# The second expert layer on packed blocks of the chosen rows

**Profiler page.** How to read it: one execution, slowest core, us unless ns; L and a number is a source line. 1 busy time by engine, 2 the same in 40 slices (tenths; PEclk the granted TensorE clock), 3 DMA queues, 4 the chain that set the end, 5 groups by cost and what they waited for, 6 DMA issues and landing times.

```text
span 677.4 us, 11254 instructions
## 1 busy us (share of the span) xinstructions
PE 502.2 (74%) x3970; PEld 389.7 (58%) x3970; DVE 512.1 (76%) x913; ACT 316.2 (47%) x627; POOL 389.5 (58%) x264
## 2 busy tenths in 40 slices
PE   5769999999999520994141148675778999999996
PEld 3437888767787420794021136564565677777774
DVE  3798999888999470595446799999757477887776
ACT  3605556665777250563043966642135344444431
POOL 3795776776999045067012568686306375666653
PEclk9888999999999555698565555565558899999999
DMA  9906000000000201601725101111000000000001
GB/s 332 312 1 182 1 0 1 1 0 1 0 1 15 111 22 56 192 17 35 262 61 31 37 22 34 33 34 37 20 3 0 0 1 0 1 0 1 1 0 32
DMA packets 48538, 32.09 MB, mean 47 GB/s; under 512 B 23928, under 2 KB 40013, under 8 KB 48094
## 3 DMA queue, kind: packets, MB, share of 16 engines
q1 hardware_dynamic: 47054, 28.76, 14.7%
q0 software_dynamic: 1280, 1.83, 0.8%
q10 hardware_dynamic: 144, 0.72, 0.3%
HBM read 25.55 MB, written 6.41 MB: 47 GB/s over the span
## 4 chain that ended last, share of the span: by engine, by line
PE 50%; DVE 28%; issue 8%; POOL 4%; ACT 4%; DMA 4%; SPq 0%; POOLq 0%; DVEq 0%; ACTq 0%
PE ps L1546 13%; PE ps L1547 12%; PE ps L1548 12%; DVE att L1313 5%; DVE ps L1325 4%; DVE mx L962 4%; PE ps L1575 2%; POOL chosen_rows L543 2%; POOL steps L627 1%; PE ps L1529 1%; DVE hh L1161 1%; DVE ps L1331 1%; PE ps L1728 1%; PE ps L1685 1%; ACT hat L803 1%
## 5 line engine op out<-in xcount | busy, mean ns | idle before, releaser
L599 POOL TENSOR_TENSOR pTl<-pT,pTh 128x512 fp32r<-128x512 f32 (+1 forms) x102 | 130.7, 1295 | 38.4 <-ACT pTh L715 23.3
L530 POOL TENSOR_TENSOR hl<-hraw,hh 128x512 fp32r<-128x512 f32 x48 | 67.9, 1415 | 62.6 <-DVE hh L1161 62.6
L714 ACT ACTIVATE pT<-ps 128x512 f32<-128x512 f32 (+1 forms) x102 | 61.3, 601 | 59.2 <-DVE ps L1022 56.1
L897 ACT ACTIVATE sg<-ps,late 128x512 f32<-128x512 f32 x64 | 43.9, 688 | 75.2 <-PE ps L1548 75.2
L1513 DVE SCALAR_TENSOR_TENSOR hraw<-ps,late,sg 128x512 f32<-128x512 f32 x64 | 47.8, 746 | 38.0 <-ACT sg L897 38.0
L627 POOL TENSOR_TENSOR steps<-hat,aseg 128x2080 f32<-128x2080 f32 x15 | 69.0, 4606 | 6.3 <-DVE att L1313 5.7
L1034 DVE TENSOR_TENSOR ps<-ps,pT 128x512 f32<-128x512 f32 x100 | 69.0, 690 | 0.4
L962 DVE TENSOR_REDUCE mx<-ps 128x1 f32<-128x512 f32 (+2 forms) x64 | 60.6, 971 | 10.8 <-PE ps L1575 10.7
L506 POOL TENSOR_TENSOR wsplit<-w,wsplit 128x512 fp32r<-128x512 f32 x24 | 31.8, 1341 | 54.5 <-ACT wsplit L727 29.9
L715 ACT ACTIVATE pTh<-ps 128x512 fp32r<-128x512 f32 (+1 forms) x102 | 61.1, 599 | 0.0
L1022 DVE TENSOR_TENSOR ps<-ps,nmB 128x512 f32<-128x512 f32 x76 | 52.8, 695 | 9.7 <-PE ps L1548 6.4
(11 more groups left out here) (256 smaller groups left out, 1288.3 us busy)
## 6 DMA issues: line engine op xcount, KB each, us to landing
w<-in_w SPq DMA_DIRECT2D x3, 2048.0 KB, 8.4
vwin<-window_values SPq DMA_DIRECT2D x128, 26.0 KB
ctxT<-in_ctxT SPq DMA_DIRECT2D x3, 1024.0 KB, 9.8
chosen_rows<-blank SPq DMA_DIRECT2D x1, 1440.0 KB, 6.6
xg<-chosen_rows SPq DMA_DIRECT2D x8, 144.0 KB, 2.2
expert_rows<-blank SPq DMA_DIRECT2D x1, 1024.0 KB, 9.5
late<-in_late SPq DMA_DIRECT2D x1, 957.0 KB, 11.1
early<-in_early ACTq DMA_DIRECT2D x1, 705.5 KB, 6.1
```

The costliest lines, as they stand in the source:

```text
L530: pool.tensor_tensor(hl[:, n % 2, c, :], hraw[:, c, :], hh[:, n % 2, c, :].bitcast(F32), ALU.subtract).then_inc(s_hlp, 1)
L599: pool.tensor_tensor(pTl[0:n, j % NPB, :], pT[0:n, j % NPB, :], pTh[0:n, j % NPB, :].bitcast(F32), ALU.subtract).then_inc(s_pl, 1)
L714: act.activation(pT[0:n, j % NPB, :], ps[0:n, j % 3, :], ACT.Exp).then_inc(s_p, 1)
```

**Timings so far.**

- median of 3 runs: 677.33 us (673.71 to 677.95)
- profiled execution: its time, its span: 679.41 us, 677.4 us
- mean granted TensorE clock: 0.806 of full
- busy, whole span: PE 502.2 (74%), DVE 512.1 (76%), ACT 316.2 (47%), POOL 389.5 (58%)
- 500 to 677 us, the dense second expert layer: PE 163.5, DVE 130.9, ACT 70.2, POOL 97.6; granted clock 0.95
- 460 to 500 us, the end of the second attention: PE 25.7, DVE 31.2, ACT 8.2, POOL 15.6; granted clock 0.50

**Computes.**

```python
x = x + attention0(ctx, layernorm(x))                     # 6404 keys
x = x + experts0(layernorm(x))                            # gelu, capacity 320 per expert
x = x + sampled_attention1(ctx, layernorm(x), mask)       # 16 heads, 5 points each
x = x + experts1(layernorm(x))

def experts1(x, Wr, br, W1, b1, W2, b2, W3, b3):          # E, D, DFF = 8, 128, 512
    logits = x @ Wr + br
    pr, idx = top_k(logits, 2)
    cw = softmax(pr) scattered to the experts idx         # 1024 x 8, two nonzero per row
    y = 0
    for e in range(8):
        h = silu(x @ W1[e] + b1[e]) * (x @ W2[e] + b2[e])
        y = y + (h @ W3[e] + b3[e]) * cw[:, e:e + 1]
    return y                                              # no capacity: every chosen row counts
```

**Patch.** The dense loop of the second expert layer is replaced. For each token its two chosen experts are ranked; each expert's rows are laid out in whole blocks of 128 slots, 23 blocks at most (2 x 1024 / 128 + 8 - 1), and the program always runs 23. New small matmuls (`block_totals`) and VectorE steps work out how many blocks each expert has, each row's slot, and each block's expert. 16 indirect DMAs write the rows with gate and target to a table, four DMAs read it back as 23 blocks. All of the weights are split ahead of the loop (24 copies on ScalarE, 24 subtractions on VectorE), where before they were split expert by expert. Per block TensorE transposes the rows, multiplies with the rows stationary and the weights moving (the expert's weights picked by a value that TensorE loaded into a register), transposes the hidden activations (4), and does 8 down matmuls whose moving side holds high and low parts of W3 side by side (256 columns). Biases are added by matmuls with a selecting column as the stationary side. Gated rows go out by one indirect DMA per block; a DMA reads the two results of each token back, and VectorE adds them to x. The transposes at the end and the matmuls that spread the gates are gone.

```diff
+NB = 2 * T // P + E - 1
+ROW1 = D + 2
+XG_CUT = [0, 2, 8, 15, NB]
...
-w1_1 = sb("w1_1", [P, E, F])
-w2_1, w3_1 = w1_0, w2_0
+with ExitStack() as whole:
+    w1_1 = whole.enter_context(nc.sbuf_tensor("w1_1", [P, E, F], F32))
+w1_1l = sb("w1_1l", [P, E, F], F32R)
+w2_1, w2_1l, w3_1 = w1_0, w1_0l, w2_0
...
+    w1s, w2s = se("w1s", [P, E, F], F32R), se("w2s", [P, E, F], F32R)
+    w3s = se("w3s", [P, E, FC, 2, D], F32R)
+    xg1 = se("xg1", [P, NB, ROW1])
+    yrow1 = se("yrow1", [P, NB, D])
...
+    sp.dma_start(xtab1.rearrange("(c p) w -> p c w", p=P),
+                 blank[:, E - 1:E - 1 + ROW1].unsqueeze(1).to_broadcast([P, NB, ROW1])).then_inc(s_init, 16)
...
+    sp.wait_ge(s_sent, 16 * 4 * TT)
+    for k in range(len(XG_CUT) - 1):
+        a, b = XG_CUT[k:k + 2]
+        if k >= 1:
+            sp.wait_ge(in_x1, 16 * k)
+        sp.dma_start(xg1[:, a:b, :], xtab1[a * P:b * P, :].rearrange("(c p) w -> p c w", p=P)).then_inc(in_x1, 16)
+    sp.wait_ge(s_ysent, 16 * (E * NSC + NB))
+    sp.dma_start(ypair1[:].rearrange("p a i d -> p (a i) d"), ytab1.rearrange("(c p) d -> p c d", p=P)).then_inc(in_y, 16)
...
@@ gpsimd @@
+    def send_blocks():
+        pool.wait_ge(s_xn, 4 * TT)
+        pool.wait_ge(s_gate, 2)
+        pool.wait_ge(s_row1, 1)
+        pool.wait_ge(s_slot, 2)
+        for i in range(TT):
+            for r in range(2):
+                pool.indirect_dma_start(out=xtab1, out_offset=bass.IndirectOffsetOnAxis(slot1[:, r, i:i + 1], 0),
+                                        in_=rows1[:, r, i, :], in_offset=None, bounds_check=NB * P - 1,
+                                        oob_is_err=False).then_inc(s_sent, 16)
+    def send_block_results(j):
+        pool.wait_ge(s_yg1, j + 1)
+        pool.indirect_dma_start(out=ytab1, out_offset=bass.IndirectOffsetOnAxis(
+            xg1[:, j, D + 1:D + 2].bitcast(U32), 0), in_=yrow1[:, j, :], in_offset=None,
+            bounds_check=2 * T - 1, oob_is_err=False).then_inc(s_ysent, 16)
...
-        low_weights(0, UPS)
-        low_weights(0, DOWN)
+        split_biases()
...
-    experts_lows()
+    send_blocks()
+    for j in range(NB):
+        send_block_results(j)
...
-    high_weights(0, UPS)
-    high_weights(0, DOWN)
...
@@ scalar @@
+    act.copy(rows1[:, 1, :, 0:D], rows1[:, 0, :, 0:D]).then_inc(s_row1, 1)
     gating(1)
+    for m, (w, high, _low) in enumerate(SPLIT1):
+        act.wait_ge(in_w1[m], 16)
+        for e in range(E):
+            act.copy(high[:, e, :], w[:, e, :]).then_inc(s_wh, 1)
+    act.wait_ge(in_w1[2], 16)
+    for e in range(E):
+        act.copy(w3s[:, e, :, 0, :], w3_1[:, e, :, :]).then_inc(s_wh, 1)
+    def high_x(j):
+        act.wait_ge(s_x1T, j + 1)
+        if j >= 3:
+            act.wait_ge(s_up1, 2 * (j - 2))
+        act.copy(x1h[:, j % 3, :], ps[:, 7, 0:P]).then_inc(s_x1h, 1)
+    def silu(j):
+        act.wait_ge(s_up1, 2 * j + 1)
+        if j >= 2:
+            act.wait_ge(s_h1, j - 1)
+        act.activation(sg[:, j % 2, :], ps[:, j % 2 * 2, :], ACT.Silu).then_inc(s_act1, 1)
+    def high_hidden(j):
+        act.wait_ge(s_hT, j + 1)
+        if j >= 2:
+            act.wait_ge(s_dn1, j - 1)
+        act.copy(hh[:, j % 2, :], ps[:, 4 + j % 2, :]).then_inc(s_hh1, 1)
+    def gate_lows(j):
+        act.wait_ge(s_dn1, j + 1)
+        if j >= 2:
+            act.wait_ge(s_yg1, j - 1)
+        act.activation(y1[:, j % 2, :], ps[:, 6, D:2 * D], ACT.Copy, scale=xg1[:, j, D:D + 1]).then_inc(s_y1, 1)
+    high_x(0)
+    for j in range(NB + 3):
+        if 3 <= j:
+            gate_lows(j - 3)
+        if j + 1 < NB:
+            high_x(j + 1)
+        if j < NB:
+            silu(j)
+        if 1 <= j <= NB:
+            high_hidden(j - 1)
...
@@ vector @@
+    def block_slots():
+        dve.wait_ge(s_tot, 1)
+        link(dve.tensor_scalar(nblk[:], ps[:, 5, 0:E], 1.0 / P, 0.5 - 0.5 / P, ALU.mult, ALU.add))
+        link(dve.tensor_scalar(nblk[:], nblk[:], MAGIC, MAGIC, ALU.add, ALU.subtract))
+        link(dve.tensor_tensor(tri[:], la("up_to_e").rearrange("p (e f) -> p e f", e=E),
+                               nblk[:].unsqueeze(1).to_broadcast([P, E, E]), ALU.mult))
+        link(dve.tensor_reduce(upto_[:], tri[:], X, ALU.add))
+        link(dve.tensor_tensor(before_[:], upto_[:], nblk[:], ALU.subtract))
+        dve.wait_ge(s_cum, 2)
+        cum = ps[:, 7, 0:TT * E].rearrange("p (i e) -> p i e", i=TT)
+        link(dve.scalar_tensor_tensor(out=cumx1[:], in0=before_[:].unsqueeze(1).to_broadcast([P, TT, E]),
+                                      scalar=float(P), in1=cum, op0=ALU.mult, op1=ALU.add))
+        dve.tensor_tensor(lg[:], cumx1[:], oh1[:], ALU.mult)
+        link(dve.tensor_tensor(lg2[:], cumx1[:], oh2[:], ALU.mult))
+        dve.tensor_reduce(slotf1[:, 0, :], lg[:], X, ALU.add)
+        link(dve.tensor_reduce(slotf1[:, 1, :], lg2[:], X, ALU.add))
+        dve.tensor_scalar(slot1[:], slotf1[:], -1.0, None, ALU.add).then_inc(s_slot, 1)
+    def experts_of_blocks():
+        link(dve.tensor_tensor(is_past[:], upto_[:].unsqueeze(1).to_broadcast([P, NB, E]),
+                               la("block").unsqueeze(2).to_broadcast([P, NB, E]), ALU.is_le))
+        link(dve.tensor_reduce(of_block[:], is_past[:], X, ALU.add))
+        dve.tensor_scalar(eid[:], of_block[0:1, :], float(E - 1), None, ALU.min).then_inc(s_eid, 1)
+        dve.tensor_scalar(sel[:], of_block[0:2 * E, :], float(E - 1), la("expert_of_row")[0:2 * E, :], ALU.min,
+                          ALU.is_equal).then_inc(s_sel, 1)
+    def split_weights():
+        for m, (w, high, low) in enumerate(SPLIT1):
+            for e in range(E):
+                dve.wait_ge(s_wh, (2 + m) * E + e + 1)
+                dve.tensor_tensor(low[:, e, :], w[:, e, :], high[:, e, :].bitcast(F32), ALU.subtract).then_inc(s_wl, 1)
+        for e in range(E):
+            dve.wait_ge(s_wh, 4 * E + e + 1)
+            dve.tensor_tensor(w3s[:, e, :, 1, :], w3_1[:, e, :, :], w3s[:, e, :, 0, :].bitcast(F32),
+                              ALU.subtract).then_inc(s_wl, 1)
+    def low_x(j):
+        dve.wait_ge(s_x1h, j + 1)
+        dve.tensor_tensor(x1l[:, j % 3, :], ps[:, 7, 0:P], x1h[:, j % 3, :].bitcast(F32),
+                          ALU.subtract).then_inc(s_x1l, 1)
+    def hidden(j):
+        dve.wait_ge(s_up1, 2 * j + 2)
+        dve.wait_ge(s_act1, j + 1)
+        if j >= 2:
+            dve.wait_ge(s_hT, j - 1)
+        dve.tensor_tensor(h1[:, j % 2, :], ps[:, j % 2 * 2 + 1, :], sg[:, j % 2, :], ALU.mult).then_inc(s_h1, 1)
+    def low_hidden(j):
+        dve.wait_ge(s_hh1, j + 1)
+        dve.tensor_tensor(hl[:, j % 2, :], ps[:, 4 + j % 2, :], hh[:, j % 2, :].bitcast(F32),
+                          ALU.subtract).then_inc(s_hl1, 1)
+    def gated_block(j):
+        dve.wait_ge(s_y1, j + 1)
+        dve.scalar_tensor_tensor(out=yrow1[:, j, :], in0=ps[:, 6, 0:D], scalar=xg1[:, j, D:D + 1],
+                                 in1=y1[:, j % 2, :], op0=ALU.mult, op1=ALU.add).then_inc(s_yg1, 1)
...
+    layernorm(3, xres, TT, rows1[:, 0, :, :])
     route(1)
+    experts_of_blocks()
+    split_weights()
+    low_x(0)
+    for j in range(NB + 3):
+        if 3 <= j:
+            gated_block(j - 3)
+        if j + 1 < NB:
+            low_x(j + 1)
+        if j < NB:
+            hidden(j)
+        if 1 <= j <= NB:
+            low_hidden(j - 1)
+    dve.wait_ge(in_y, 32)
+    for h in range(NH):
+        ts = slice(NTH * h, NTH * (h + 1))
+        link(dve.tensor_tensor(xres[:, ts, :], xres[:, ts, :], ypair1[:, 0, ts, :], ALU.add))
+        dve.tensor_tensor(xres[:, ts, :], xres[:, ts, :], ypair1[:, 1, ts, :], ALU.add).then_inc(s_x, 1)
...
@@ tensor @@
+    def block_totals():
+        pe.wait_ge(s_oh, 2)
+        for i in range(TT):
+            last = pe.matmul(ps[:, 5, 0:E], la("ones"), tmp8[:, i, :], start=(i == 0), stop=(i == TT - 1))
+        last.then_inc(s_tot, 1)
...
+    def turn_x(j):
+        pe.wait_ge(in_x1, 16 * ([j < b for b in XG_CUT[1:]].index(True) + 1))
+        if j >= 1:
+            pe.wait_ge(s_x1l, j)
+        pe.transpose(ps[:, 7, 0:P], xg1[:, j, 0:D], ea("ident")).then_inc(s_x1T, 1)
+    def up_block(j, e):
+        pe.wait_ge(s_x1h, j + 1)
+        pe.wait_ge(s_x1l, j + 1)
+        if j >= 2:
+            pe.wait_ge(s_h1, j - 1)
+        xh, xl = x1h[:, j % 3, :], x1l[:, j % 3, :]
+        for m, (_w, high, low) in enumerate(SPLIT1):
+            dst = ps[:, j % 2 * 2 + m, :]
+            pe.matmul(dst, sel[:, j:j + 1].to_broadcast([2 * E, P]), bsplit[:, m * F:(m + 1) * F], start=True, stop=False)
+            three(dst, xh, xl, high[:, e, :], low[:, e, :], False, True).then_inc(s_up1, 1)
+    def turn_hidden(j):
+        pe.wait_ge(s_h1, j + 1)
+        if j >= 2:
+            pe.wait_ge(s_hl1, j - 1)
+        for c in range(FC):
+            last = pe.transpose(ps[:, 4 + j % 2, c * P:(c + 1) * P], h1[:, j % 2, c * P:(c + 1) * P], ea("ident"))
+        last.then_inc(s_hT, 1)
+    def down_block(j, e):
+        pe.wait_ge(s_hh1, j + 1)
```

(188 more changed lines are left out.)

121 lines of the change are left out of this document (32 added, 89 removed).

**After the run.** Run time went up by 1.6%.

The kernel takes 687.16 us (median of 4 runs, 684.7 to 688.5) where the one before takes 676.56 in the same session: a ratio of 1.0158, 95% interval 1.0113 to 1.0203. It is slower by about 10.6 us; the forecast was 665 us, range 652 to 684, faster by over 1% with a chance of 0.66.

What follows compares the result with a forecast made beforehand. The prediction took TensorE to bound the second expert layer, before and in the new loop. Loop start at 543, plus 107 us for loop, half clock and drain, plus a 14.5 us tail, gave about 665 us, range 652 to 684.

Steps and rivals of the forecast that it cites:

- the price of the biases: In the new loop, per block: bias and waits together put at 0.4 us, beside the matmul and transpose terms.
- The sum of 4.3: In the new loop: one block's matmuls, five transposes, bias and waits take about 4.3 us, 99 us for 23 blocks.
- should fit under the writes: Ahead of the loop: 24 weight copies, 24 subtractions and loading 23 registers should be hidden under the 16 indirect writes.
- the chain to the first rows: From second routing maximum to first transposed rows: 33.8 us as in the first layer; loop starts near 543.
- The allowance for half clock: At the loop's start and end: about 8 us added for a start at half clock and for the drain.
- The named danger: In the loop: register addresses stall TensorE or 256-column loads don't hide; block 5.3 us, total about 688; slower-by-over-1% chance 0.15.
- The tail: After the last indirect write: 8.4 us to the sum, four additions of 0.7, store 2.9, about 14.5 in all.
- TensorE as the limit of the loop: In the loop: about 4.3 us per block on TensorE against under 2 us on VectorE or ScalarE.

**Why the prediction was wrong.**

- **The main cause of the slowdown: 16-row matmuls between 128-row ones.** The new loop adds the biases by three matmuls per block whose two sides have 16 rows, among 19 matmuls and transposes of 128 rows. With the same three matmuls widened to 128 rows of mostly zeros, and nothing else changed but the zeroing, the kernel took 656.12 us instead of 687.16, and 0.97 of the kernel before instead of 1.016. The block took 3.43 us instead of 4.54; without the bias matmuls it took 2.87. So their own work costs 0.56 us per block and the changes of shape 1.11, over 23 blocks 25.5 us; the remaining 5.6 of the 31.1 us between the spans (684.7 and 653.6) lie mostly in the clock, which rose within 6 us of the loop's start instead of after 19 (0.8 us lie ahead of the loop). That few rows alone are the reason does not fit the kernel before: there one 8-row matmul behind another in a run started 0.23 us after it, the usual distance, though this rests on one pair at full clock. The Trainium skill, page "TensorEngine Tiling (Array Packing)", section Key Properties, says that "Changing tiling mode (not just tile) drains the TensorE". The distances fit a drain, with 0.33 us ahead of a 16-row matmul and 0.43 behind it where 128-row matmuls start 0.23 apart; no run here shows in which tiling mode a matmul ran.
- **The step that failed in the loop: the price of the biases.** A block was summed as 1.9 us for eight matmuls of 512 columns, which hold two of the three bias matmuls, 1.0 to 1.4 for the down matmuls, 0.8 for five transposes and "bias and waits 0.4". That leaves the biases 0.9 us at most, and they took 1.67. The rest, 3.2 to 3.6 us in that sum with six up matmuls, took 2.87, mostly as four transposes took 0.36 us. The sum of 4.3 against 4.54 looks close only because two errors cancelled. The row that would have warned stood in the trace of the kernel before: its dense loop had two 8-row matmuls per step that spread the gates, and around them matmuls started 0.32 to 0.34 us apart instead of 0.23. That pair cost about 0.4 us more than its own work in a step of 38 matmuls; here three single ones cost 1.1 in 22.
- **The step that failed ahead of the loop, and the larger part of the miss: that the weights' splitting "should fit under the writes".** By duration it did, and the length of the chain to the first rows was taken from the first expert layer. But the first indirect write began within 0.02 us of VectorE's run of 24 subtractions and was held until about 1 us after they ended, 15.41 us instead of 0.98. With those subtractions off VectorE (low parts copied by ScalarE instead) all writes took 1.0 us and the kernel 672.99 us, 14.2 less. With the subtractions begun after the fourth write none was held, and eight took 1.4 to 1.5 us. The chain came out at 553.9 and not 543; without the hold the first rows are transposed at 538.0. The Trainium skill, page "SBUF — State Buffer", section Who interferes with whom, says that a `tensor_tensor` with both inputs in SBUF contends with GpSimd's reads; the runs agree that such instructions delay GpSimd's writes, by 0.4 to 0.5 us each in a series under way and by 14.4 us where both began together. Subtractions that began 1.01 us (first expert layer) or 0.19 us ahead of a write did not hold it. Why one write is held and the others are only stretched is not shown.
- **The allowance for half clock was too small.** "About 8 us for a start at half clock and for the drain" stood in the sum without a row. The dense loop of the kernel before had full clock 2.9 us after its first matmul, but it fell to half again from about 520.7 to 530.3, right behind a wait of 2.2 us and five 8-row matmuls. Here half clock alone lasted 19 us and cost 8.4: with TensorE kept busy for 35 us ahead of the loop, the first five blocks took 16.0 us instead of 24.4. With the subtractions off VectorE, 8.7 us of idle matmuls ahead of the loop did not help: the clock fell back and the time was 672.88 us against 672.99. With the biases' matmuls widened to 128 rows or left out, full clock came within 6 us. What in a mixed loop holds the clock down is not settled beyond that.
- **The named danger did not come true.** Operand addresses from a register were feared to stall TensorE. With constant experts a block took the same 4.5 us. The block time named with that danger (5.3 us, end at 688) comes near the measured end by accident: the block took 4.54.
- **What held.** The tail: 14.0 us from the last indirect write to the end, forecast 14.5 (the terms given for it, 8.4, four times 0.7 and 2.9, add up to 14.1). TensorE as the limit of the loop: from 554 to 662 us it was idle for 0.8 us in all. The chain ahead of the loop, but for the hold: 33.6 us with no subtractions on VectorE, where the first expert layer took 33.8. The bookkeeping of the miss in spans: 10.9 us ahead of the loop, 9.8 in loop and drain (116.8 against 107), -0.5 in the tail, which are the 20.2 between 664.5 and 684.7.

**What to carry to other kernels.**

Price a matmul by what stands beside it: a small one with few rows between full-row ones costs its own stream and two changes of shape, and widening it with zero rows can be a cheap cure (31 us here, for more arithmetic). When GpSimd's indirect DMAs are on the critical path, look at what VectorE begins in the same moment; here it helped to let the writes get under way first (span 678.1 instead of 684.7 in one execution). When a term is called small, look for one row in the old trace in which the same kind of instruction stands, and measure the distance between starts around it.

**What was not expected of the hardware.**

- One indirect DMA of GpSimd took 15.41 us beside 24 two-input VectorE instructions of 0.61 us distance; begun four writes later, the same instructions only stretched writes from 0.98 to 1.50 us.
- With 23 register loads from SBUF ahead of it, TensorE's next matmul started 15.0 us after the values were ready (516.62, 531.63), and 15.2 us after (514.75, 529.93) where VectorE had no subtractions. It lay under the wait for the rows here.
- TensorE stayed at half clock for 19 to 28 us while it was busy in the loop with 16-row matmuls, and for under 6 us in the same loop with 128 rows.
- A float32 transpose of 128 columns started 0.09 us after the one before it (four in 0.36 us), about half of what the last transposes of the kernel before suggested (0.67 for four, with the end of the last one in it).
